# Node groups of a graph layer: the second normalisation on VectorE, the second bias added by GpSimd

### Which function is being tuned?

```python
h0  = maximum(_layernorm(x), 0)
# the layer, on h0:
xn  = layernorm(h0, g1, b1)
msg = relu(xn[src] + edge_attr)
aggr = segment_sum(msg, dst, num_segments=N)
h   = (1.0 + eps_gin) * xn + aggr
h   = relu(h @ Wg1 + bg1) @ Wg2 + bg2
x1  = h0 + h
xn2 = layernorm(x1, g2, b2)
f   = gelu(xn2 @ Wf1 + bf1) @ Wf2 + bf2
out = x + (x1 + f)
```

### What was edited?

The normalised value `xn2 = (x2 - mean) * r3` was made by GpSimd as `x2 * r3 + nb3`, with `nb3 = -mean * r3` computed first. Now VectorE makes it in four passes of subtract and multiply, after its passes for `w`. The bias `bg2` was put into `ps_g` by one product of PE with a matrix of ones; now GpSimd adds it to `h` in place (128x512), before VectorE adds `h` to `ps_g`. The setup of the bias as high and low parts becomes four copies.

```diff
@@ gpsimd, period
                     nc.gpsimd.tensor_tensor(r3[:, :], var3[:, :], neg_half[:, 0:TILES], ALU.pow).then_inc(n_r3, 1)
-                    pool.wait_ge(n_r3, g.done())
-                    nc.gpsimd.tensor_tensor(nb3[:, :], neg3[:, :], r3[:, :], ALU.mult).then_inc(n_nb3, 1)
-                    pool.wait_ge(n_nb3, g.done())
-                    if g.low >= 2:
-                        pool.wait_ge(n_psx, g.done(back=2))
-                    nc.gpsimd.nop(nofuse=True)
-                    for j in range(TILES):
-                        last_xn2 = nc.gpsimd.tensor_scalar(xn2[g.slot(2)][:, j, :], x2[g.slot(2)][:, j, :], r3[:, j:j + 1], nb3[:, j:j + 1], ALU.mult, ALU.add)
-                    last_xn2.then_inc(n_xn2, 1)
+                if gin:
+                    pool.wait_ge(n_h, gin.done())
+                    pool.wait_ge(prep, 4)
+                    h_flat = h[gin.slot(2)][:, :, :].rearrange("p j f -> p (j f)")
+                    nc.gpsimd.tensor_tensor(h_flat, h_flat, bg2_tiles[:, :], ALU.add).then_inc(n_hb, 1)
@@ vector, setup
-            nc.vector.tensor_copy(ones[:, :], ones_f32[:, :])
-            nc.vector.tensor_copy(bg2_hi[:, :], bg2_rows[:, :]).then_inc(prep, 1)
+            for j in range(TILES):
+                last_tile = nc.vector.tensor_copy(bg2_tiles[:, j * P:(j + 1) * P], bg2_rows[:, :])
+            last_tile.then_inc(prep, 1)
...
-            for j in range(TILES):
-                last_part = nc.vector.scalar_tensor_tensor(out=bg2_parts[:, j * P:(j + 1) * P], in0=bg2_hi[:, :].bitcast(f32), scalar=ident[:, 0:1],
-                                                           in1=bg2_row1[:, :], op0=ALU.mult, op1=ALU.add)
-            last_part.then_inc(parts_ready, 1)
@@ vector, period
                     dve.wait_ge(n_psg, g.done())
-                    dve.wait_ge(n_h, g.done())
+                    dve.wait_ge(n_hb, g.done())
...
                     dve.wait_ge(n_raw3, norm2.done())
+                    if norm2.low >= 1:
+                        dve.wait_ge(n_xn2, norm2.done(back=1))
...
                     dve.wait_ge(n_mv3, norm2.done())
-                    nc.vector.tensor_scalar(neg3[:, :], mv3[:, :, 0], -1.0, None, ALU.mult)
                     nc.vector.tensor_scalar(var3[:, :], mv3[:, :, 1], LN_EPS, None, ALU.add).then_inc(n_var3, 1)
...
                     last_w.then_inc(n_w, 1)
+                if norm2:
+
+                    g = norm2
+                    dve.wait_ge(n_r3, g.done())
+                    dve.wait_ge(n_mv3, g.done())
+                    if g.low >= 2:
+                        dve.wait_ge(n_psx, g.done(back=2))
+                    for j in range(TILES):
+                        last_xn2 = nc.vector.tensor_scalar(xn2[g.slot(2)][:, j, :], x2[g.slot(2)][:, j, :], mv3[:, j, 0:1], r3[:, j:j + 1], ALU.subtract, ALU.mult)
+                    last_xn2.then_inc(n_xn2, 1)
@@ tensor, period
-                    nc.tensor.matmul(ps_g[:, :], ones[:, :], bg2_parts[:, :], start=True, stop=False)
                     pe.wait_ge(n_aT, g.done())
                     for j in range(TILES):
-                        last_g = nc.tensor.matmul(ps_g[:, j * P:(j + 1) * P], aT[:, j * P:(j + 1) * P], wg2[:, :], start=False, stop=(j == TILES - 1))
+                        last_g = nc.tensor.matmul(ps_g[:, j * P:(j + 1) * P], aT[:, j * P:(j + 1) * P], wg2[:, :], start=(j == 0), stop=(j == TILES - 1))
```

More of the change, by code:

```diff
@@ L97, in gnn_layer @@
         bg1_col = sb("bg1_col", [P, 1])
-        ones_f32 = sb("ones_f32", [P, P])
-        ones = sb("ones", [P, P], f32r)
         bg2_rows = sb("bg2_rows", [P, P])
[L101 to L104, removed]
+        bg2_tiles = sb("bg2_tiles", [P, ROWS])
         bf2_col = sb("bf2_col", [P, 1])
@@ L166, in gnn_layer @@
         neg1 = [sb(f"neg1_{k}", [P, TILES]) for k in range(2)]
-        neg3 = sb("neg3", [P, TILES])
         var12 = [sb(f"var12_{k}", [P, 2 * TILES]) for k in range(2)]
@@ L171, in gnn_layer @@
         r3 = sb("r3", [P, TILES])
-        nb3 = sb("nb3", [P, TILES])
         zT = sb("zT", [P, ROWS])
@@ L203, in gnn_layer @@
         params_in, weights_in, consts_set, ident_ready, prep = sem("params_in"), sem("weights_in"), sem("consts_set"), sem("ident_ready"), sem("prep")
-        bf1_folded, parts_ready, fill_ready, table_filled = sem("bf1_folded"), sem("parts_ready"), sem("fill_ready"), [sem(f"table_filled_{k}") for k in range(FR)]
+        bf1_folded, fill_ready, table_filled = sem("bf1_folded"), sem("fill_ready"), [sem(f"table_filled_{k}") for k in range(FR)]
         last_set, index_in, edge_in, gathered = sem("last_set"), sem("index_in"), [sem(f"edge_in_{k}") for k in range(ER)], [sem(f"gathered_{k}") for k in range(GR)]
@@ L215, in gnn_layer @@
         n_var1, n_var2, n_w, n_r12, n_h, n_z = (sem(n) for n in ("n_var1", "n_var2", "n_w", "n_r12", "n_h", "n_z"))
-        n_psz, n_zT, n_psa, n_aT, n_psg, n_x2, n_gelu_hi, n_gelu_lo = (sem(n) for n in ("n_psz", "n_zT", "n_psa", "n_aT", "n_psg", "n_x2", "n_gelu_hi", "n_gelu_lo"))
-        n_raw3, n_mv3, n_var3, n_r3, n_nb3, n_xn2, n_res = (sem(n) for n in ("n_raw3", "n_mv3", "n_var3", "n_r3", "n_nb3", "n_xn2", "n_res"))
+        n_hb, n_psz, n_zT, n_psa, n_aT, n_psg, n_x2, n_gelu_hi, n_gelu_lo = (sem(n) for n in ("n_hb", "n_psz", "n_zT", "n_psa", "n_aT", "n_psg", "n_x2", "n_gelu_hi", "n_gelu_lo"))
+        n_raw3, n_mv3, n_var3, n_r3, n_xn2, n_res = (sem(n) for n in ("n_raw3", "n_mv3", "n_var3", "n_r3", "n_xn2", "n_res"))
         n_psx, n_hi, n_lo, n_psh, n_gelu, n_used, n_yT, n_psy, n_y = (sem(n) for n in ("n_psx", "n_hi", "n_lo", "n_psh", "n_gelu", "n_used", "n_yT", "n_psy", "n_y"))
@@ L350, in _ @@
             nc.gpsimd.memset(ones_f[:, :], 1.0)
-            nc.gpsimd.memset(ones_f32[:, :], 1.0)
             nc.gpsimd.memset(neg_half[:, :], -0.5)
@@ L705, in _ @@
                 nc.vector.tensor_copy(wf2_hi[:, c, :], wf2[:, c, :])
-            nc.vector.tensor_copy(ones[:, :], ones_f32[:, :])
-            nc.vector.tensor_copy(bg2_hi[:, :], bg2_rows[:, :]).then_inc(prep, 1)
+            for j in range(TILES):
+                last_tile = nc.vector.tensor_copy(bg2_tiles[:, j * P:(j + 1) * P], bg2_rows[:, :])
+            last_tile.then_inc(prep, 1)
             dve.wait_ge(prep, 4)
             for c in range(SPLIT):
[L710 to L714, removed]
-            for j in range(TILES):
-                last_part = nc.vector.scalar_tensor_tensor(out=bg2_parts[:, j * P:(j + 1) * P], in0=bg2_hi[:, :].bitcast(f32), scalar=ident[:, 0:1],
-                                                           in1=bg2_row1[:, :], op0=ALU.mult, op1=ALU.add)
-            last_part.then_inc(parts_ready, 1)
+                last_lo = nc.vector.tensor_tensor(wf2_lo[:, c, :], wf2[:, c, :], wf2_hi[:, c, :].bitcast(f32), ALU.subtract)
+            last_lo.then_inc(prep, 1)
             dve.wait_ge(bf1_folded, 1)
@@ L965, in period @@
                     transposes(ps_x, flat(xn2[g.slot(2)])).then_inc(n_psx, 1)
-            pe.wait_ge(parts_ready, 2)
+            pe.wait_ge(prep, 5)
             node_turns(pe, period)
```

### Where does the old version spend its time?

The page is one execution under the profiler, slowest core; times in us unless marked ns, Lnnn a source line. Parts: engine busy times, 40 slices in busy tenths (PEclk is TensorE's granted clock), DMA queues, the critical chain, the costliest instruction groups (busy, mean ns, idle before and its releaser), DMA issues.

```text
span 1281.2 us, 25978 instructions
## 1 busy us (share of the span) xinstructions
PE 1097.9 (86%) x5668; PEld 852.0 (67%) x5668; DVE 1024.7 (80%) x5029; ACT 902.0 (70%) x1967; POOL 1122.3 (88%) x1193
## 2 busy tenths in 40 slices
PE   1887764444069999999999999999999999999998
PEld 1877764434047777777777777777777777777775
DVE  4999983526068989898989898988898988888882
ACT  1333331102049999999999989898989899999985
POOL 5777888886669999999999999999999999999995
PEclk7888887676559999999999999999999999999999
DMA  8995443333322222222222222222222222222320
GB/s 292 412 362 112 71 63 51 40 38 29 27 61 75 76 98 74 98 74 98 74 98 74 98 74 95 77 89 83 87 85 85 87 82 90 77 95 74 98 75 34
DMA packets 79212, 124.25 MB, mean 97 GB/s; under 512 B 16333, under 2 KB 30285, under 8 KB 79170
## 3 DMA queue, kind: packets, MB, share of 16 engines
q1 hardware_dynamic: 58636, 105.31, 23.7%
q0 software_dynamic: 17600, 13.12, 7.2%
q10 hardware_dynamic: 2934, 5.35, 1.3%
HBM read 65.29 MB, written 58.46 MB: 97 GB/s over the span
## 4 chain that ended last, share of the span: by engine, by line
PE 71%; DVE 10%; POOL 9%; issue 5%; DMA 3%; ACT 1%; SPq 0%; DVEq 0%; POOLq 0%
PE ps_h L896 21%; PE ps_y L911 13%; POOL aggregate_table L384 7%; PE ps_g L955 7%; PE ps_a L942 7%; PE ps_zy L878 7%; PE ps_y L906 4%; PE ps_y L908 4%; PE ps_y L907 4%; PE ps_x L878 3%; DMA aggregate_table<-sums,where_i 2%; DVE same L624 2%; PE ps_g L952 2%; DVE ws L691 1%; DVE pre L652 1%
## 5 line engine op out<-in xcount | busy, mean ns | idle before, releaser
L499 ACT ACTIVATE hT<-ps_h,bf_all 128x512 f32<-128x512 f32 x392 | 270.6, 691 | 7.1 <-PE ps_h L896 1.1
L400 POOL TENSOR_TENSOR hT_lo<-hT,hT_hi 128x512 fp32r<-128x512 f32 x196 | 246.6, 1279 | 3.3 <-ACT hT_hi L504 3.3
L432 POOL TENSOR_SCALAR xn<-x,r,nb 128x128 f32<-128x128 f32 x392 | 198.4, 519 | 19.8 <-POOL nb L426 19.8
L384 POOL DMA_INDIRECT aggregate_table<-sums,where_i x100 | 162.2, 1622 | 49.7 <-issue 31.0
L911 PE MATMUL ps_y<-hT,wf 128*128 128x512 f32 x392 | 200.3, 593 | 1.3 <-ACT hT L499 1.3
L417 POOL TENSOR_TENSOR r<-var,neg_half 128x8 f32<-128x8 f32 x98 | 162.1, 1655 | 23.8 <-DVE var L765 22.5
L896 PE MATMUL ps_h<-xT_hi,wf_hi 128*128 128x512 f32 x392 | 172.3, 439 | 0.6 <-DVE xT_lo L754 0.6
L821 DVE SCALAR_TENSOR_TENSOR z<-w,r,tab 128x128 f32<-128x128 f32 x392 | 124.3, 375 | 43.6 <-DMA tab<-aggregate_table 43.4
L896 PE MATMUL ps_h<-xT_lo,wf_hi 128*128 128x512 f32 x392 | 155.5, 397 | 0.0
L896 PE MATMUL ps_h<-xT_hi,wf_lo 128*128 128x512 f32 x392 | 154.9, 395 | 0.0
L504 ACT ACTIVATE hT_hi<-ps_h,bf_all 128x512 fp32r<-128x512 f32 x196 | 134.1, 684 | 0.0
(11 more groups left out here) (119 smaller groups left out, 2654.6 us busy)
## 6 DMA issues: line engine op xcount, KB each, us to landing
aggregate_table<-fill_rows SPq DMA_DIRECT2D x25, 1024.0 KB, 13.1
xn<-x_dram SPq DMA_DIRECT2D x98, 256.0 KB, 2.8
tab<-aggregate_table SPq DMA_DIRECT2D x98, 256.0 KB, 2.7
out_dram<-y SPq DMA_DIRECT2D x98, 256.0 KB, 2.1
attr<-edge_attr_dram ACTq DMA_DIRECT2D x20, 256.0 KB, 3.0
aggregate_table<-sums,where_i POOLq DMA_INDIRECT x100, 3.3
attr<-edge_attr_dram SPq DMA_DIRECT2D x4, 256.0 KB, 5.1
xs<-x_dram,src_i POOLq DMA_INDIRECT x64, 5.6
```

Of the source, the lines that this page charges most:

```text
L384: nc.gpsimd.indirect_dma_start(table, bass.IndirectOffsetOnAxis(where_i[k][:, j:j + 1], 0), sums[k][:, j, :], None, compute_op=ALU.add).th ...
L400: nc.gpsimd.tensor_tensor(hT_lo[:, c, :], hT[:, c, :], hT_hi[:, c, :].bitcast(f32), ALU.subtract).then_inc(n_gelu_lo, 1)
L432: last_xn2 = nc.gpsimd.tensor_scalar(xn2[g.slot(2)][:, j, :], x2[g.slot(2)][:, j, :], r3[:, j:j + 1], nb3[:, j:j + 1], ALU.mult, ALU.add)
L499: nc.scalar.activation(hT[:, c, :], ps_h[c % 3][:, :], ACT.Gelu, bias=bf1_all[:, c:c + 1]).then_inc(n_gelu, 1)
```

### What were the times without the change?

| | before |
|---|---|
| time, median of 3 runs | 1281.61 us (1281.43 to 1282.75) |
| the profiled execution, its own time | 1282.93 us |
| its span in the trace | 1281.2 us |
| PE busy | 1097.9 us (86%) |
| VectorE (DVE) busy | 1024.7 us (80%) |
| ScalarE (ACT) busy | 902.0 us (70%) |
| GpSimd (POOL) busy | 1122.3 us (88%) |
| POOL L432, the normalisation, 4 passes a group | 198.4 us in 98 groups |
| DVE waits for ACT before L746 and L754, 500 to 1200 us (76 groups) | 22.8 us and 36.5 us |
| POOL L409, a sum of two 128x512 tiles | 126.9 us in 98 groups, 1295 ns each |

### What happened to the run time?

Slower: a run takes 23.8% more time than it did.

| | before | after |
|---|---|---|
| time, median | 1282.18 us (4 runs beside the changed kernel) | 1586.39 us (1583.66 to 1588.14, 4 runs) |
| ratio | | 1.2376, 95% interval 1.2356 to 1.2396 |
| span in the trace | 1281.2 us | 1584.2 us |
| one node group, 600 to 1100 us | 9.20 us | 12.43 us |
| VectorE busy | 80% | 87% |

What follows compares the result with a forecast made beforehand. The prediction took PE, waiting for ScalarE's third GELU, to bound the groups at 9.10 us. Gains of 0.09 us in some 94 groups (8.5 us) and about 1 us from filling the pipeline gave 1272 us, range 1261 to 1281.

Steps and rivals of the forecast that it cites:

- VectorE just follows, at 8.96 us a group: In the node groups, VectorE: 9.19 - 0.94 of waits + 0.71 = 8.96 us, below the new period of 9.10.
- Being held up by GpSimd: Node groups: VectorE's four normalisation passes slow or held, 9.3 us a group, kernel 1291 us; chance of slower 0.12.
- Four normalisation passes add 0.79 us: VectorE in each group: 0.20 us a pass, four add 0.79 us, less 0.08 for the negation that goes.
- What VectorE's work has to fit into: Node groups: VectorE's 8.96 us of work was compared with the new period of 9.10 us.
- PE does not keep the 0.23 us, as it comes to wait for the third GELU: PE's down projection in each group: of 0.23 us saved, about 0.09 is gained, the rest becomes waiting for ScalarE.
- the 0.09 us that the prediction gave the GELU: PE's weight load behind the third GELU, each group: the loop can give about 0.09 us, 8.5 us in some 94 groups.
- GpSimd gets room: GpSimd, 95% busy in the node groups, loses about 2.6 us a group and gains an addition of 1.30 us.

### Why was the prediction wrong?

The forecast was 1272 us, a little faster. The kernel took 1586.39 us, 1.2376 times the time before.

**The main cause.** GpSimd's passes that read two 128x512 tensors from SBUF last 1.28 us. A VectorE pass with two SBUF tensors, or a subtract-and-multiply from SBUF to SBUF, that begins while one runs does not finish until it ends; a pass already under way for 0.1 us or more stays short. The change put three of these GpSimd passes beside VectorE's `w` (a pass with two SBUF tensors, four a group) and `xn2`: the `h` addition is new, the two `hT_lo` passes (low part of the hidden values) come before VectorE's `y` (its sum for the output) instead of after its start, and VectorE's work of the kind that can be held is four passes longer. `w` went from 0.343 to a median of 1.35 us, and 3.0 of the 3.23 us that a group got longer are held time. With the three GpSimd passes replaced by powers of six columns that keep GpSimd busy just as long, the same kernel took 1303.98 us. That run settles it against GpSimd's busy time, its order and VectorE's own length. With the three passes cut into quarters, the same work on the same data, the kernel took 1495.92 us, so it is not the amount of data either.

**VectorE just follows, at 8.96 us a group: this step failed.** It took VectorE's work in the kernel before, added 0.71 us net for the normalisation and found it to fit into a group, as if a pass had one length wherever it runs. The term left out of the forecast was the hold, 3.0 us a group. Being held up by GpSimd was named as a way to lose, at 9.3 us a group; the group took 12.43. The kernel before showed the ground for a better estimate. There VectorE passes with an operand in PSUM ran beside GpSimd's 1.28 us passes (`y`, `x2` and `xT_lo`, 0.68, 0.68 and 0.69 us, never longer), `w` ran beside powers of a few columns, and `z` beside GpSimd's four short normalisation passes. `z` came out at up to 0.48 instead of 0.34 us there, and those GpSimd passes at 0.58 instead of 0.45. That was the sign of the contention, and laying the new order over the old one would have shown which passes would meet.

The Trainium skill, on the page "SBUF — State Buffer", section "SBUF: two separate sides", says that VectorE and GpSimd share a port pair as an exclusive lock held for the whole instruction, which a VectorE instruction needs when it has two SBUF inputs or runs in a 2-port mode. The traces agree for GpSimd's passes over 128 or 512 columns: in the changed kernel the 120 held passes from 600 to 1100 us ended 0.02 to 0.16 us after a GpSimd pass, and with the passes cut into quarters the longest pass of `w` fell from 1.45 to 0.63 us and the kernel took 1495.92 us. By that rule alone three 1.28 us passes a group can cost up to 3.8 us (an estimate from the page's rule and the measured pass length). For GpSimd's powers of a few columns no trace agrees: beside powers of 128x4 and 128x6, of 1.0 to 1.5 us, `w` kept 0.33 to 0.35 us.

**Four normalisation passes add 0.79 us: too small.** The 0.20 us a pass was read from a pass of the setup that multiplies by one scalar operand. The pass of the change has two, for the mean and the factor, and took 0.256 us where nothing held it, 1.03 us for four.

**What VectorE's work has to fit into: the wrong loop.** The sum compared VectorE's busy work with the period. With no holds left (all three GpSimd passes made powers) a group still took 9.44 us, 0.24 more than in the kernel before. VectorE's work alone had been put at 9.04 for this run, an estimate from the same traces. The trace of that run shows a loop that the prediction never looked at: `y`, then SyncE's store and two loads in order, 2.9 us of landing, then VectorE's statistics, `w`, `xn2`, `z` and `y` again, 4.90 + 4.55 us. In the kernel before the second part was 3.65 us and the first had slack, at 5.55. In all five kernels measured with the normalisation on VectorE the first part was 4.85 to 4.90 us. That loop is read from the traces and adds up; it was not tried by changing the order of SyncE, so it is argued and not shown.

**PE does not keep the 0.23 us, as it comes to wait for the third GELU: open.** In the changed kernel PE does not set the time, so nothing of it was seen there. With PE's bias pass taken out of the kernel before and nothing else changed, a group became 0.06 us shorter and the kernel 0.53% faster (0.37 to 0.69%). That is near the 0.09 us that the prediction gave the GELU, but as GpSimd still normalised there, its own work, busy 96% of the time with no wait for another engine above 0.10 us, accounts for the 9.14 us a group. The number of this step was nearly met, by luck as far as these runs go: its reason was not tested.

**GpSimd gets room: right, and it did not help.** It fell from 88% to 65% busy. Its work became only 92 us shorter (1122 to 1031 us); most of the room is waiting for a late VectorE, 338 us of it before the 128x512 sum that needs `x2`.

**The two halves.** Moving only the normalisation took 1489.23 us (held time again, 1.98 us a group). Moving only the bias took 1390.75 us: GpSimd, already at 95%, got 1.3 us more a group, and a group took 10.37 us. Neither half is good alone in this order of work. Each is one run.

### What carries over to other kernels?

When work moves between VectorE and GpSimd, list which instructions of the two will run at the same time, and of those which have both inputs, or input and output of a tensor-and-scalar pass, in SBUF. Each such meeting can cost what is left of the other engine's instruction, so a long GpSimd pass beside many short VectorE passes is the worst case, and adding up each engine's busy time misses it. In a profile a mean that has grown with a median or maximum near the length of another engine's pass is the sign: read the spread and the timeline before the mean.

### What did the runs show of the hardware?

- The length of a hold does not depend on the size of the VectorE pass. With the bias moved and the normalisation left on GpSimd, one of 128x4 with two SBUF tensors, 0.16 us unheld, took a median of 1.28 us beside GpSimd's 1.29 us sum.
- A GpSimd power of 128x4 or 128x6 lasts 1.0 to 1.5 us and holds no VectorE pass: `w` beside it stayed at 0.33 to 0.35 us, `xn2` beside 128x6 at 0.39 or less. Beside the power of 128x8 (1.65 us) the negation of 128x4 kept 0.17 to 0.18 us, while beside `hT_lo` it took 0.84 to 1.07.
- Statistics passes of VectorE and its passes with an operand in PSUM were not held beside GpSimd's 1.28 us passes: 0.28 us, and 0.67 to 0.69 us at 128x512.
- Twelve quarter passes of GpSimd (0.46 to 0.50 us each) still cost VectorE 2.1 us a group, against 3.0 us for three whole ones: cutting them bounds one hold and does not end the contention.
